# The second layer's attention and experts pipelined over batches, all score maxima taken among the experts

## What was changed

The loop runs over pairs of batches, with two sets of the laid-out queries and keys, of their parts and of the residual. All 48 score blocks of batch b+1, and the transposes of two of the three groups of maxima, become "items" that are spread over experts 2 to 8 of batch b (`ITEM_TURNS`), in the two banks `psB` and `psC` in turn; for batch 0 they run ahead of the loop. The third group of maxima is transposed in the second softmax round. Inside a turn some items stand between the two weights of an expert, some behind its second weight and some behind the output of the expert before. The query projection moves to softmax rounds 6 and 8, key projection, key split and value projection stay in the junction in another order, and the gate chain (now 20 steps) stands ahead of the maxima on VectorE. The shared expert comes first. ScalarE evacuates each expert's output, scaled by its weight, and GpSimd adds it to the residual. Half of the transposed copies move from ScalarE to VectorE, or both of them for the query side.

```diff
-EARLY_HEADS = 3
-EARLY_EXPERT = E + 1 - EARLY_HEADS * TC // 2
-MAXIMA_AFTER = {0: 1, 5: 2}
 PSLOTS = 3
+def score_items():
+    items = []
+    for g in range(HG):
+        items += [("s", q) for q in range(g * HPG * TC, (g + 1) * HPG * TC)]
+        if g >= 1:
+            items.insert(len(items) - HPG * TC + 4, ("n", g - 1))
+    return items
+ITEMS = score_items()
+ITEM_TURNS = [0, 0, 7, 7, 7, 7, 7, 8, 7]
+assert sum(ITEM_TURNS) == len(ITEMS)
+EXPERT_ORDER = [E] + list(range(E))
...
-        w3_sb = sb("w3_sb", [P, HT, E * D])
...
+        h_acc = [h, sb("h_acc1", [P, TC, D])]
+        parts = [sb(f"parts{i}", [KP, 3, KT, T], BF16) for i in range(2)]
+        qs = [sb(f"qs{i}", [99, HEADS, T], BF16) for i in range(2)]
+        ks = [sb(f"ks{i}", [99, HEADS, T], BF16) for i in range(2)]
...
+        y_e = [sb(f"y_e{i}", [P, TC, D]) for i in range(2)]
...
+        FRONT_BANKS = (psY[0:KP, 0, :], psY[0:KP, 1, :])
+        Q_BANKS = (psY[0:KP, 2, :], psY[0:KP, 0, :])
+        K_BANKS = (psY[0:KP, 2, :], psC[0:KP, :])
+        V_BANKS = (psB[:], psW[:, 2, :])
+        ITEM_BANKS = (psB, psC)
+        def maximum_of(q):
+            return q + q // (HPG * TC) + 1
+        def split_of(g):
+            return (HPG * TC + 1) * (g + 1)
+        def items_of(e):
+            first = sum(ITEM_TURNS[:e])
+            return list(range(first, first + ITEM_TURNS[e]))
+        def pairs(eng, stage):
+            with eng.Fori(0, NB - 1, 2) as b:
+                for half in range(2):
+                    stage(Turn(b, half), half)
...
+            def lay_out(b, par, which):
                 sp.wait_ge(qk_step.sem, qk_step.at(b, 7 * which + 7))
                 sp.dma_start(parts_dram[which].rearrange("r (k p) t -> p (r k) t", p=KP),
-                             parts[:].rearrange("p r k t -> p (r k) t")).then_inc(parts_out.sem, 16)
-            def lay_out_parts(b):
-                sp.wait_ge(parts_out.sem, parts_out.at(b, 16 * 2))
-                for which, (dst, sent) in enumerate(((qs, q_sent), (ks, k_sent))):
-                    for j, pair in enumerate(PRODUCTS):
-                        sp.dma_start(dst[HD * j:HD * (j + 1), :, :],
-                                     parts_dram[which, pair[which]].rearrange("(h d) t -> d h t", d=HD)).then_inc(sent.sem, 16)
+                             parts[which][:].rearrange("p r k t -> p (r k) t")).then_inc(parts_out.sem, 16)
+                sp.wait_ge(parts_out.sem, parts_out.at(b, 16 * (which + 1)))
+                dst, sent = ((qs[par], q_sent), (ks[par], k_sent))[which]
+                for j, pair in enumerate(PRODUCTS):
+                    sp.dma_start(dst[HD * j:HD * (j + 1), :, :],
+                                 parts_dram[which, pair[which]].rearrange("(h d) t -> d h t", d=HD)).then_inc(sent.sem, 16)
+            def send_maxima(b, par, g):
+                sp.wait_ge(nm_c.sem, nm_c.at(b, g + 1))
+                sp.dma_start(nm_dram[g], nm_T[:]).then_inc(nm_out.sem, 16)
+                sp.wait_ge(nm_out.sem, nm_out.at(b, 16 * (g + 1)))
+                sp.dma_start(qs[par][96:99, HPG * g:HPG * (g + 1), :],
+                             nm_dram[g].rearrange("(r h) t -> r h t", r=3)).then_inc(nm_sent[g].sem, 16)
...
+            def add_expert(b, par, e):
+                pool.wait_ge(fev.sem, fev.at(b, TC * (e + 1)))
+                if e >= 1:
+                    pool.wait_ge(facc.sem, facc.at(b, e))
+                pool.tensor_tensor(h_acc[par][:], h_acc[par][:], y_e[e % 2][:], ALU.add).then_inc(facc.sem, 1)
...
+            def copy_items(b, turn):
+                for j in turn:
+                    kind, g = ITEMS[j]
+                    if kind == "n":
+                        copy_maxima(b, g, ITEM_BANKS[j % 2])
+            def take_expert(b, e):
+                if e == 1:
+                    act.wait_ge(gate.sem, gate.at(b, gate.per))
+                if e >= 2:
+                    act.wait_ge(facc.sem, facc.at(b, e - 1))
+                w = EXPERT_ORDER[e]
+                for c in range(TC):
+                    if c % 2 == 0:
+                        act.wait_ge(fout.sem, fout.at(b, 2 * e + c // 2 + 1))
+                    act.activation(y_e[e % 2][:, c, :], psY[:, 1 + c // 2, (c % 2) * D:(c % 2 + 1) * D], ACT.Copy,
+                                   scale=cw[:, c, w:w + 1]).then_inc(fev.sem, 1)
...
+                for call in range(2):
+                    copy_half(n4, b, call, 0, xnT, n4_banks[0])
...
+                    act.wait_ge(fp1.sem, fp1.at(b, e + 1))
                     if e >= 3:
                         act.wait_ge(fsilu.sem, fsilu.at(b, e - 2))
                     act.activation(th[:, e % 3, :], psW[:, e % 2, :], ACT.Tanh, scale=0.5).then_inc(ftanh.sem, 1)
+                    copy_items(b + 1, items_of(e))
+                    if e >= 1:
+                        take_expert(b, e - 1)
...
+            def maximum(b, j):
+                q = ITEMS[j][1]
+                hd, c = divmod(q, TC)
+                dve.wait_ge(s1.sem, s1.at(b, q + 1))
+                dve.tensor_reduce(neg_max[:, c, hd:hd + 1], ITEM_BANKS[j % 2][:], AX.X, ALU.max,
                                   negate=True).then_inc(mx.sem, 1)
+                if (q + 1) % (HPG * TC) == 0:
+                    split_maxima(b, q // (HPG * TC))
+            def maxima(b, turn):
+                for j in turn:
+                    if ITEMS[j][0] == "s":
+                        maximum(b, j)
...
+            def enter(b, par):
+                add_experts(b)
+                moments(n3, b, 0, h_in)
+                normalise(n3, b, 0, xn, h_in)
+                dve.wait_ge(h_free3.sem, h_free3.at(b, 1))
+                dve.tensor_tensor(h_acc[par][:], h_in[:], bo_sb[:].unsqueeze(1).to_broadcast([P, TC, D]), ALU.add).then_inc(based.sem, 1)
+                for k in range(KT):
+                    dve.wait_ge(n3.tr.sem, n3.tr.at(b, k + 1))
+                    dve.tensor_copy(xqT[:, k, :], FRONT_BANKS[k]).then_inc(n3.T.sem, 1)
...
+                enter(b + 1, 1 - par)
                 copy_group(0)
-                normalise(n3, b + 1, 0, xn, h_in)
+                split(b + 1, 0)
                 copy_group(1)
-                split_first(b + 1, 0)
-                split_rest(b + 1, 0)
                 copy_group(2)
                 o_bank = (psY[:, 0], psY[:, 1], psY[:, 2], psC[:])
...
-                        src = psY[:, 1 + c // 2, (c % 2) * D:(c % 2 + 1) * D]
-                        if e >= 1:
-                            dve.wait_ge(facc.sem, facc.at(b, TC * (e - 1) + c + 1))
-                        dve.scalar_tensor_tensor(out=h[:, c, :], in0=src, scalar=cw[:, c, e:e + 1],
-                                                 in1=h[:, c, :], op0=ALU.mult, op1=ALU.add).then_inc(facc.sem, 1)
+                    dve.wait_ge(resid3.sem, resid3.at(b, c2 + 1))
+                    for c in (2 * c2, 2 * c2 + 1):
+                        dve.bn_stats(stats[:, c, :], h[:, c, :]).then_inc(n4.step.sem, 1)
+                aggregates(n4, b, 0)
+                normalise(n4, b, 0, xn, h)
+                copy_second_half(b, 1)
+                split(b + 1, 1)
+                choose_experts(b)
                 for e in range(E + 1):
+                    turn = items_of(e)
+                    maxima(b + 1, turn[0:4])
                     dve.wait_ge(ftanh.sem, ftanh.at(b, e + 1))
...
+                    dve.wait_ge(fp.sem, fp.at(b, e + 1))
                     if e >= 2:
-                        dve.wait_ge(fout.sem, fout.at(b, e - 1))
+                        dve.wait_ge(fout.sem, fout.at(b, 2 * (e - 1)))
                     h2 = psW[:, 2, :] if e % 2 == 0 else psY[:, 0, :]
                     dve.scalar_tensor_tensor(out=hid[e % 2][:], in0=sl[:], scalar=0.5, in1=h2,
                                              op0=ALU.mult, op1=ALU.mult).then_inc(fhid.sem, 1)
-                    if e >= 1:
-                        accumulate2(e - 1)
...
+                dve.tensor_copy(xnT[:, 1, :], psW[0:KP, 1, :]).then_inc(n4_half.sem, 1)
...
+            def item(b, par, j):
+                if j >= 2:
+                    kind, i = ITEMS[j - 2]
+                    if kind == "s":
+                        pe.wait_ge(mx.sem, mx.at(b, maximum_of(i)))
+                    else:
+                        pe.wait_ge(nm_c.sem, nm_c.at(b, i + 1))
+                kind, i = ITEMS[j]
+                if kind == "s":
+                    hd, c = divmod(i, TC)
+                    pe.matmul(ITEM_BANKS[j % 2][:], qs[par][0:96, hd, c * P:(c + 1) * P], ks[par][0:96, hd, :],
+                              start=True, stop=True).then_inc(s1.sem, 1)
+                else:
+                    transpose_maxima(b, i, ITEM_BANKS[j % 2])
...
-                for hd in range(EARLY_HEADS, 2 * HPG):
-                    for c in range(TC):
-                        scores(b, hd, c)
-                    if hd == HPG:
-                        transpose_maxima(0)
```

(178 more changed lines are left out.)

253 lines of the change are left out of this document (104 added, 149 removed).

## What the kernel has to compute

```
def _L1_attn_ref(x, W_qkv, b_qkv, W_out, b_out):       # 12 heads of 16
    q, k, v = split(x @ W_qkv + b_qkv)
    scores = einsum('bhqd,bhkd->bhqk', q, k) / sqrt(16)
    attn = softmax(scores, axis=-1)
    return (einsum('bhqk,bhkd->bhqd', attn, v)) @ W_out + b_out
def _L1_ffn_ref(x, gate_weight, gate_bias, w1, w2, w3, sw1, sw2, sw3):
    weights, indices = _gate(x, gate_weight, gate_bias)  # best 2 of 4 groups, then best 2 of 8 experts
    cw = zeros((T, 8)).at[arange(T)[:, None], indices].add(weights)
    h = silu(x @ w1[e]) * (x @ w3[e])                    # all 8 experts, inner width 128
    y = sum over e of cw[:, e] * (h @ w2[e])
    return y + (silu(x @ sw1) * (x @ sw3)) @ sw2         # the shared ninth expert
h = h + _L0_ffn_ref(_layernorm(h), ...)
h = h + _L1_attn_ref(_layernorm(h), ...)
h = h + _L1_ffn_ref(_layernorm(h), ...)
```

## Where the time went without the edit

| quantity | value |
|---|---|
| time, median of 3 runs | 7237.9 us (7227.68 to 7248.73) |
| time of the profiled execution | 7223.73 us |
| its span | 7221.9 us |
| mean granted TensorE clock | 0.926 of full speed |
| busy PE / DVE / ACT / POOL | 6267.6 / 5434.2 / 4666.7 / 4135.8 us |

### Its profile

How to read it: one execution, slowest core, us unless ns; L and a number is a source line. 1 busy time by engine, 2 the same in 40 slices (tenths; PEclk the granted TensorE clock), 3 DMA queues, 4 the chain that set the end, 5 groups by cost and what they waited for, 6 DMA issues and landing times.

```text
span 7221.9 us, 118963 instructions
## 1 busy us (share of the span) xinstructions
PE 6267.6 (87%) x39876; PEld 4702.3 (65%) x39877; DVE 5434.2 (75%) x6099; ACT 4666.7 (65%) x8596; POOL 4135.8 (57%) x2489
## 2 busy tenths in 40 slices
PE   6889989989989989989989994896888888888888
PEld 4788888788788788788788784562443343343344
DVE  4898898898898898898898895224666666666666
ACT  5989889889889889889899893232222222322322
POOL 4999999999999999999999994120000000000000
PEclk9999999999999999999999997997888888888888
DMA  1111211111111121121121123211211121121121
GB/s 54 65 69 68 70 68 67 69 67 68 67 69 68 65 71 68 64 72 68 64 72 68 64 75 85 52 37 39 44 29 34 33 40 34 30 43 29 31 46 29
DMA packets 177543, 408.05 MB, mean 57 GB/s; under 512 B 18128, under 2 KB 136528, under 8 KB 144224
## 3 DMA queue, kind: packets, MB, share of 16 engines
q1 hardware_dynamic: 167200, 381.18, 18.1%
q0 software_dynamic: 9792, 20.10, 0.9%
HBM read 350.82 MB, written 50.40 MB: 56 GB/s over the span
## 4 chain that ended last, share of the span: by engine, by line
issue 46%; POOL 38%; PE 10%; DVE 3%; ACT 2%; SPq 1%; DMA 1%; POOLq 0%; DVEq 0%; ACTq 0%
POOL state L733 34%; PE psW L1726 3%; POOL b_diag L737 2%; DVE state L1111 2%; PE psY L1736 1%; POOL x_sorted L746 1%; PE psYT L1536 1%; PE psC L1726 1%; PE psD L1526 1%; POOL rows_in L718 1%; ACT decay L850 1%; ACT dT L861 1%; PE psD L1527 0%; PE psB L1749 0%; SPq L568 0%
## 5 line engine op out<-in xcount | busy, mean ns | idle before, releaser
L733 POOL TENSOR_TENSOR state<-state,c_ring 128x1024 f32<-128x1024 f32 x1536 | 3663.9, 2407 | 308.7 <-DVE state L1111 301.7
L1111 DVE TENSOR_TENSOR_SCAN state<-decay,psD 128x1024 f32<-128x1024 f32 x1536 | 3420.7, 2271 | 389.8 <-PE psD L1527 308.5
L850 ACT ACTIVATE decay<-dt,a_neg 128x511 f32<-128x511 f32 x3072 | 2039.7, 714 | 341.5 <-DVE state L1111 335.2
L1526 PE MATMUL psD<-ident,dT 128*128 128x128 f32 x9216 | 1574.2, 281 | 281.8 <-DVE state L1111 268.8
L861 ACT ACTIVATE dT<-uT,bT 128x384 f32<-128x384 f32 x3072 | 1708.7, 606 | 4.9 <-PE psD L1527 4.7
L1536 PE MATMUL psYT<-ident,state 128*128 128x128 f32 x12288 | 1628.4, 277 | 50.2 <-POOL state L733 40.0
L1536 PEld LDWEIGHTS psYT<-ident,state 128*128 128x128 f32 x12288 | 1414.5, 143 | 81.2 <-POOL state L733 80.7
L1526 PEld LDWEIGHTS psD<-ident,dT 128*128 128x128 f32 x9216 | 1117.8, 144 | 510.2 <-DVE state L1111 358.5
L689 POOL TENSOR_TENSOR rstd<-vare,neg_half 128x4 f32<-128x4 f32 x33 | 33.3, 1008 | 2187.4 <-DVE vare L1097 2187.4
L1527 PE MATMUL psD<-b_diag,uT 128*128 128x128 f32 x6144 | 1213.2, 280 | 0.0
L1527 PEld LDWEIGHTS psD<-b_diag,uT 128*128 128x128 f32 x6144 | 954.0, 196 | 0.0
(11 more groups left out here) (274 smaller groups left out, 6370.5 us busy)
## 6 DMA issues: line engine op xcount, KB each, us to landing
c_ring<-c_dram SPq DMA_DIRECT2D x256, 1024.0 KB, 4.7
parts_dram<-parts SPq DMA_DIRECT2D x34, 576.0 KB, 3.7
qs<-parts_dram SPq DMA_DIRECT2D x102, 192.0 KB, 6.1
ks<-parts_dram SPq DMA_DIRECT2D x102, 192.0 KB, 12.2
xt_in<-x_sorted SPq DMA_DIRECT2D x72, 96.5 KB, 1.9
h_in<-h_dram SPq DMA_DIRECT2D x17, 384.0 KB, 3.4
y_in<-y_tok SPq DMA_DIRECT2D x17, 384.0 KB, 4.0
w_sb<-w SPq DMA_DIRECT2D x4, 1536.0 KB, 20.0
```

The costliest lines, as they stand in the source:

```text
L733: pool.tensor_tensor(state[v % STATES][:], state[v % STATES][:], by, ALU.mult).then_inc(weighed.sem, 1)
L850: last = act.activation(decay[v % DECAYS][:, j, 1:T], dt[par][:, m, 1:T], ACT.Exp, scale=a_neg[:, m, n:n + 1])
L1111: dve.tensor_tensor_scan(flat(state[v % STATES]), flat(decay[v % DECAYS]), flat(psD[v % 2]), 0.0, ALU.mult, ALU.add).then_inc(scanned.sem, 1)
L1526: pe.transpose(psD[v % 2][:, j, c * P:(c + 1) * P], dT[n % DRIVES][:, c, m * P:(m + 1) * P], ident[:])
```

## Measured

Change in run time: -1.4%.

| quantity | before | after |
|---|---|---|
| time, median of 4 runs each | 7237.38 us | 7139.55 us (7132.64 to 7146.95) |
| ratio to before | | 0.9864 [0.9845, 0.9884] |
| span of the profiled execution | 7221.9 us | 7130.9 us |
| mean granted TensorE clock | 0.926 | 0.948 |
| first to last gate evaluation (15 passes) | 5079.3 to 7157.6 us | 5075.3 to 7043.7 us |

The change saves 98 us, 1.4%. In the spans of the two profiled executions it is 91.0: the first gate comes 4.0 us sooner, fifteen passes are 7.33 us shorter each (109.9), and the stretch from the last gate to the end grows from 64.3 to 87.2 us (22.9 back), because the last pass now takes all the scores and maxima of a batch behind the last one under its experts. Of the 4.0 us, 3.2 stand ahead of layer 1: its first query projection starts at 4947.0 us instead of 4950.2.

What follows compares the result with a forecast made beforehand. Handoffs, not a full engine, were taken to bound a pass; 124 us instead of 132.2, sixteen times, less about 23 for batch 0, gave about 7125 us, moved toward 6990 to predict 7085, range 6980 to 7180.

Steps and rivals of the forecast that it cites:

- Softmax, put at 36 us: Softmax of the new pass: twelve rounds paced by four exponentials, about 30 us, 36 with projections, transposes and the tail.
- The turn, put at 7.5 us: Each of seven experts' turns: fourth score at about 4.3 us, then VectorE's chain with handoffs; 7.5 us, 52 in all.
- 57 were summed up with the start at a lower clock: From first early score: 52 us for seven turns, 3 for last expert and evacuation, 2 for half clock from junction waits.
- Junction and first two experts, put at 31 us: VectorE busy with key split and gate chain until about 25 us, then the key layout must land; 31 us.
- The pass before, put at 132.2 us: Length taken for each of the old kernel's sixteen passes over batches, from which the new pass was subtracted.
- 8 to 9 us a pass: Gain claimed for each pass, with the new pass at 124 us; some 135 us in sixteen passes.
- the sum itself gave 7125: Whole kernel: some 135 us gained in sixteen passes, about 23 lost on batch 0's maxima, giving about 7125 us.
- a 6990: Time claimed if turns overlap better, as TensorE's dense 29.30 of 30 us suggested; 7085 was taken between it and 7125.
- About 23 us for batch 0's maxima ahead of the loop: Ahead of the loop: batch 0's 36 additional maxima were to cost about 23 us of the gain.
- Accumulation "off the path" on ScalarE and GpSimd: VectorE loses 36 accumulations of 0.41 us a pass to ScalarE and GpSimd, where they delay nothing.
- The other side, turns at half clock and 7500 us: Stalls in each turn keep TensorE at half clock, a turn takes about 12 us; about 7500 us, chance of slower 0.08.

## Looking back

### Why the prediction was right in direction and range, and what missed

The time fell by 98 us, from 7237.38 to 7139.55, and 7085 with 6980 to 7180 was forecast: faster, inside the range, but the gain forecast was half as large again.

**The main cause: the scores run under the experts, and softmax is rid of them.** The kernel before spent 20.4 us of a pass on scores and maxima alone, at a mean granted clock of 0.57, and had sixteen further scores in its first four softmax rounds. Put under the experts, a score lengthens an expert's turn, that is its matmuls with the scores between them, by 0.39 us (4.73 us without scores, 7.48 with seven); alone in a row it takes 0.70. With all fifty items (48 scores, two transposes of maxima) moved behind the last expert and all else of the change kept, the kernel took 7346.42 us: 207 more than the changed kernel and 109 more than the one before. So the gain hangs on this place: shown. What moving only the sixteen scores of softmax would bring was not tried.

**Why only 98 us.** The turns gave nearly all of the removed stretch back: from the gate to the next softmax a pass took 79.9 us before and takes 79.8 now. What is left is softmax without scores (43.3 to 37.3 us) and 1.3 us behind it, in the junction (the projections, norm and gate between softmax and the experts), whose new order was not tried by itself. In one pass of each kernel the first four softmax rounds alone went from 16.19 to 9.71 us.

**Softmax, put at 36 us:** 37.3. Near; a round of four exponentials without other work takes 2.06 + 0.41 us, nearly as summed, and three rounds with transposes or projections take 3.4 to 4.3.

**The turn, put at 7.5 us by the chain of maximum, two products and maximum:** 7.48, with the seventh score waiting 1.06 us as described. With the products behind all maxima of a turn the turn fell to 6.99 us and the time to 7111.98 us, so the products' part in the chain is shown; of the expected 55 to 80 us only 28 came, as a wait of 0.57 us remained and a turn with a split of maxima grew. Turns that hold a split or a transpose of maxima as well take longer, one of them 9.60 us, and that was left out of the sum: the stretch from the first early score on is 59.1 us where 57 were summed up with the start at a lower clock. It is 57.5 to 58.4 us in the passes inside an iteration of the loop and 60.2 to 61.2 in those that end one.

**Junction and first two experts, put at 31 us:** 34.8, the term of the new pass that was mis-sized most. VectorE was through with key split and gate chain 25.5 us after the junction's start, as put; but the layout of the keys needs the split alone, which was done at 20.0 us, and the first score came 14.8 us behind it: 3.7 us for writing the parts to memory and 11.1 for reading them back. Some 6 us behind VectorE's work had been allowed, and it took 9.3. With the layout read from the query parts, which are there earlier, the kernel took 7054.09 us, 85 less, and the score matmuls' wait for the layout, 58.1 us in sixteen passes, was gone: shown that the layout sets this stretch.

**The pass before, put at 132.2 us:** that was the length of the window, not of a pass, which was 138.55 by the gate's rows. Both sides of the subtraction were too short, 132.2 against 138.55 and 124 against 131.23, and the two errors, 6.4 and 7.2 us, cancel: that 8 to 9 us a pass came out close to the measured 7.3 is luck.

**The step that failed** is the last one: the sum itself gave 7125, 15 us from the time, and the forecast was then moved by 40 us toward a 6990 for which there was no sum, because TensorE had been busy 29.30 of 30 us in the old turns. Those turns had two scores each and no maximum between the products and the next score; their density says nothing of a turn with seven, in which TensorE worked 6.42 of 7.48 us.

**About 23 us for batch 0's maxima ahead of the loop:** a loss of that size came, but elsewhere, and that the sizes agree is luck too. From the first query projection to the first gate it took 128.3 us instead of 129.1, so the maxima ahead of the loop ate most of the 7.33 us that a pass gains, and no more; the 22.9 us are at the end, where the last pass takes all scores and maxima of a batch that doesn't exist.

**Accumulation "off the path" on ScalarE and GpSimd:** right for the turns. Put back on VectorE it cost 26 us in all, 7165.08, although the turn stayed at 7.39 us; the loss is a wait of 2.61 us at the end of the pass.

**Not foreseen: the loop's end.** The kernel before with two batches per iteration and nothing else took 7211.34 us, 26 less than 7236.92, because VectorE's 3.0 us of idle time at the end of an iteration then comes every second pass. How much of these 26 us is inside the 98 no run shows by itself, since the changed kernel needs pairs for its double buffers. Its trace allows an estimate: at an iteration's end TensorE waits 2.3 us for nothing but issue, and eight more such ends would cost about 18 us.

The Trainium skill, "Runtime: NRT & Kernel Launch", section "Instruction fetch mechanics", says that a taken branch to instructions outside the fetched pages stalls until they are fetched. The trace agrees in that the idle time at the end of an iteration, 3.01 us on VectorE, is put down to nothing but issue and is gone inside an iteration of two batches; which pages were fetched no run here shows.

**The other side, turns at half clock and 7500 us,** did not come: the granted clock in the turns is 1.00, with 1.06 us of waiting in each.

### What to carry to other kernels

When work is moved under another stage, sum the new stage as the longest chain of handoffs through its buffers and not as the busy time of its engines, and then keep to that sum. Take the length of a loop's pass from the first and last start of an instruction that runs once per pass. Before hiding a stage, look at what its first instruction will wait for: here, with a layout through memory out of the way, the kernel took 85 us less, nearly as much as the whole change gained.

### What the runs showed of the hardware that had not been expected

GpSimd's addition holds some of VectorE's instructions and not others. The cast of 16 elements a partition, 0.175 us otherwise, took 1.29 us and ended at 5658.82, where the addition that began 0.54 us ahead of it ended at 5658.79; it took 1.77 us where it began 0.06 us behind the addition's start. The product of two operands in SBUF for `h_in` took 0.598 us on the average, and 0.413 in the kernel without GpSimd's addition; the maxima and hidden products, which read PSUM, stayed at 0.69. The Trainium skill, "SBUF — State Buffer", section "SBUF: two separate sides", says that VectorE and GpSimd share a pair of ports, which whoever comes first holds for its whole instruction, against VectorE's instructions that use both ports or have two inputs in SBUF. The trace agrees, with the numbers above.

TensorE's clock fell to its lower level, 0.50, in a row of scores in which the engine was busy 23.15 of 29.00 us with short waits for the maxima, after it had been at 1.00 in turns without a gap. The clock was the smaller part of the row's price: two scores took 1.19 us at the row's start, where 1.00 was still granted, and 1.39 at 0.50.
